# Sixteen layer normalisations of a transformer block move from VectorE to ScalarE

## The chip, the cores and the metric

One Trainium2 chip, eight cores, each running the same program on its own share of the data, with no exchange between them. The metric is the device time of the slowest core in microseconds, the median of the runs.

## The reference

Two layers on x of 2 x 1024 x 256, with a context of 2 x 64 x 256. Each of four sub-layers adds its result to x; before the first three x is normalised (mean and variance over the 256 features, eps 1e-5), before the fourth by its root mean square:

```python
x = x + xattn0(layernorm(x), ctx, Wq, Wk, Wv, Wo, bo)   # 8 heads of 64, softmax, keys in 4 windows
x = x + ffn0(layernorm(x), W1, b1, W2, b2)              # linear, one pair of weights for each 256 tokens
x = x + xattn1(layernorm(x), ctx, ctx, Wq, Wk, Wv, Wo)  # 16 heads of 16, sigmoid of the scores
x = x + ffn1(layernorm(x), gamma_x, gamma_slot, slots, w1, w2)  # soft mixture over 1024 slots, gelu
```

The fourth takes the normalised x, scales it by its norm, and multiplies by gamma. The kernel folds this into one scale per token: the deviation from the mean over a root of the variance, with a floor.

## The kernel before

A core holds one batch row of 1024 tokens in `xs` (128 partitions, eight tiles of 256 features) and works in four groups g = 0 to 3 of 256 tokens (two tiles). Each group goes through four chains, A (first attention), B (linear ffn), C (second attention) and D (the mixture). Every chain begins with the same normalisation, so there are sixteen of them, named here by chain and group, A.0 to D.3:

- `stats` (line 678) and `aggr` (688) on VectorE: mean and variance of each tile, into the small tiles `bn` and `mv`.
- `rstd` (445) on GpSimd: variance plus eps, then the power -0.5 on 128x2 (line 451), into `rs`; it raises the semaphore `rs_ready` by 1.
- `normed` (705) on VectorE: for each of the two tiles one instruction, subtract the mean and multiply by `rs` (line 710), from `xs` into `lnx`, 128x256 in fp32. It raises `ln_ready` twice.
- `xT` (922) on TensorE: four transposes of `lnx` into PSUM (line 933); the step `xT_out` splits them, the high part on ScalarE (a copy rounded to fp32r, line 515), the low part on VectorE (line 676).
- In chain D the step `normed_out` also keeps the normalised tokens themselves as a high part (ScalarE, `xn_hi`, 604) and a low part (GpSimd, `xn_lo`, 470).

Nearly every product is done three times with high and low parts (`split3`, lines 289 to 293). Groups overlap: while one group is in chain D, the next is in C or B. After the last group come the logits of all 1024 slots against all tokens (`L_part`, `L`), exponentials, transposes, the slots' inputs (`S`), the expert's two layers (`hidden`, `expert`) and `combine`.

The order of the work is written out by hand in `ORDER` (line 50). It is one list of steps; each engine walks it and issues the steps for which it has a function, in that order, so each engine's queue is in the order of the list, and a wait in a step holds every later step of that engine. SP, the DMA queue, walks it too: it issues the loads of the ffn weights `w12r` behind `fuse`, after all first loads (lines 348 to 364), the last of which is the 1 MB tile `slot_s` (line 364), and the moves of `kw` and `q_stack`.

Steps that the prediction names, beside the normalisations: `fuse` (TensorE, line 1048: products of the two ffn weight matrices), `squares` (ScalarE, 566: sums of squares of `slot_s`, waits for its landing), `softmax` (ScalarE, 538; behind the one of group 3 stands a small sigmoid, line 667, that brings the table load forward), `ffn` (TensorE, 1061), `attend` (1038), `sig` and `sig_out` (TensorE 1090 and ScalarE 593: scores of the second attention and their sigmoid; a `sig` waits until the sigmoid of the one two before it is done, line 1104), `val` (1115) and `val_out` (ScalarE's `o_hi` 600, VectorE's `o_lo` 834), `proj` (1130, waits for `o_lo`), `query` (1077), and `proj_out`, the residual on VectorE (720).

Of the kernel before, what the change touches and what calls it, by code (L numbers as in the profile page):

```python
# [50 lines left out]
warm keys keys_out stats.A.0 aggr.A.0 rstd.A.0 values normed.A.0 fuse.0.0 heads_k values_out stats.A.1 aggr.A.1 heads_k_out bias.0.0  # L51
fuse.0.1 xT.A.0 xT_out.A.0 rstd.A.1 heads_v normed.A.1 scores.0 heads_v_out scores_max.0 bias.0.1 fuse.0.2 bias.0.2 scores_out.0
bias.0.3 bias_sum.0.0 bias_sum.0.1 stats.A.2 xT.A.1 fuse.0.3 aggr.A.2 stats.A.3 softmax.0 softmax_sum.0 xT_out.A.1 softmax_rec.0
heads_v_lo rstd.A.2 zsplit.0 l1_keys softmax_out.0 probsT.0 csplit.0 scores.1 probsT_out.0 wqo attend.0 fuse.1.0 normed.A.2
scores_max.1 scores_out.1 fuse.1.1 attend_out.0 softmax.1 xT.A.2 aggr.A.3 bias.1.0 bias.1.1 bias.1.2 bias.1.3 stats.B.0 aggr.B.0
squares.0 softmax_sum.1 l1_keys_out softmax_rec.1 softmax_out.1 xT_out.A.2 fuse.1.2 squares.1 probsT.1 scores.2 rstd.A.3 rstd.B.0
normed.B.0 probsT_out.1 xT.B.0 scores_max.2 scores_out.2 softmax.2 normed.A.3 softmax_sum.2 attend.1 fuse.1.3 xT_out.B.0
attend_out.1 stats.B.1 wqo_lo se_scale xT.A.3 softmax_rec.2 xT_out.A.3 ffn.0 aggr.B.1 bias_sum.1.0 rstd.B.1 l1_values ffn_out.0
scores.3 csplit.1 softmax_out.2 stats.C.0 probsT.2 l1_values_out probsT_out.2 fuse.2.0 scores_max.3 se.0 aggr.C.0 scores_out.3
softmax.3 normed.B.1 attend.2 rstd.C.0 normed.C.0 softmax_sum.3 xT.C.0 softmax_rec.3 attend_out.2 xT_out.C.0 softmax_out.3 se_out.0  # L60
bias_sum.1.1 bias.2.0 xT.B.1 query.0 probsT.3 zsplit.1 xT_out.B.1 se.1 bias.2.1 se_out.1 stats.B.2 bias.2.2 ffn.1 ffn_out.1 se.2
query_out.0 bias.2.3 bias_sum.2.0 stats.C.1 probsT_out.3 fuse.2.1 fuse.2.2 aggr.C.1 rstd.C.1 aggr.B.2 rstd.B.2 fuse.2.3 se_out.2
# [1260 lines left out]
```

## Time and profile before

| | |
|---|---|
| median of 3 runs | 240.16 us (237.97 to 241.01) |
| profiled execution, its slowest core (core 7) | span 240.2 us, from first to last instruction |
| spans of its eight cores | 229.5 to 240.2 us |
| TensorE busy | 212.2 us, 88% |
| VectorE busy | 141.1 us, 59% |
| ScalarE busy | 100.7 us, 42% |
| GpSimd busy | 83.3 us, 35% |

The profiled execution has its own time; the metric is the slowest core's, and the span of that core stands for it. The table of cores shows the spans, the page one core's busy shares and forty slices. A timeline row has the start, the duration, the engine, the line, the instruction with its output and inputs, and in brackets how long the engine sat idle before it and what released it. DVE is VectorE, ACT ScalarE, POOL GpSimd, PE TensorE, PEld its weight loads, and PEclk the share of full speed granted to TensorE.

### The profile page before, as it was taken

The numbers are of one execution on the slowest core, as the hardware profiler recorded it, in microseconds if no ns is written. First come the engines' busy times: TensorE is split into PE (matmuls) and PEld (weight loads), VectorE is DVE, ScalarE is ACT, GpSimd is POOL, SyncE is SP. The second block draws the span as 40 slices with busy tenths as digits, with TensorE's granted clock in tenths as the row PEclk, the third lists the DMA queues.
The fourth block names the chain that finished last, engine by engine and source line by source line (L and its number), as shares of the span: only waits on it lengthen the run. The fifth ranks groups of instructions, "written<-read, shape, count | busy, mean of one in ns | idle before, by whom it ended". The sixth has DMA issues, their size and how long they took to land.

```text
span 240.2 us, 3927 instructions; the slowest of 8 cores (229.5 to 240.2 us)
## 1 busy us (share of the span) xinstructions
PE 212.2 (88%) x1536; PEld 194.7 (81%) x1536; DVE 141.1 (59%) x269; ACT 100.7 (42%) x177; POOL 83.3 (35%) x92
## 2 busy tenths in 40 slices
PE   8564996909877999999998999999999999999995
PEld 8453775808767999788868887999999999999995
DVE  0022398526996686977768345464788548284611
ACT  2000205064133335446753695977567172242300
POOL 2011479766858499844553200000001052000000
PEclk9755899995996799999999999999999999999999
DMA  5988899898440042305003100000000000000001
GB/s 119 265 185 232 185 242 280 201 255 239 103 119 4 1 104 62 96 3 176 3 0 111 68 0 3 0 0 3 0 0 4 0 3 0 0 3 0 4 0 44
DMA packets 13413, 18.71 MB, mean 78 GB/s; under 512 B 1105, under 2 KB 7889, under 8 KB 13394
## 3 DMA queue, kind: packets, MB, share of 16 engines
q1 hardware_dynamic: 12178, 16.75, 26.5%
q10 hardware_dynamic: 1216, 1.70, 2.8%
q8 instruction: 12, 0.20, 0.4%
q14 instruction: 7, 0.06, 0.1%
HBM read 16.23 MB, written 0.26 MB: 69 GB/s over the span
## 4 chain that ended last, share of the span: by engine, by line
PE 46%; DVE 17%; SPq 12%; ACT 9%; DMA 9%; issue 4%; POOL 2%; DVEq 0%; ACTq 0%
PE psum L291 13%; PE psum L293 12%; PE psum L292 12%; DMA slot_s<-in_slot 9%; SPq L337 6%; SPq L346 4%; ACT ef L612 4%; DVE e_lo L676 3%; DVE small L844 3%; PE psum L1056 3%; DVE top L879 2%; DVE lnB L710 2%; POOL small L451 2%; SPq L363 1%; PE psum L933 1%
## 5 line engine op out<-in xcount | busy, mean ns | idle before, releaser
L1056 PE MATMUL psum<-w12r 128*128 128x256 f32 x128 | 31.9, 398 | 4.4 <-DMA w12r<-in_fw 4.4
L1056 PEld LDWEIGHTS psum<-w12r 128*128 128x128 f32 x128 | 24.5, 200 | 8.1 <-DMA w12r<-in_fw 4.6
L485 POOL TENSOR_TENSOR w_lo<-w_f,w_hi 128x512 fp32r<-128x512 f32 x4 | 5.1, 1294 | 52.0 <-ACT w_hi L515 52.0
L428 POOL TENSOR_TENSOR prod<-w12r,pack 128x512 f32<-128x512 f32 x16 | 16.5, 1045 | 10.8 <-DMA w12r<-in_fw 10.1
L686 DVE BATCH_NORM_STATS2 small<-xs 128x6 f32<-128x256 f32 x32 | 11.9, 414 | 13.0 <-DMA xs<-in_x 12.8
L291 PE MATMUL psum<-e_lo,xn_hi 128*128 128x256 f32 x64 | 18.3, 287 | 0.0
L291 PE MATMUL psum<-w_lo,h_hi 128*128 128x256 f32 x64 | 18.3, 286 | 0.0
L291 PE MATMUL psum<-slT_lo,w_hi 128*128 128x256 f32 x64 | 18.3, 285 | 0.0
L293 PE MATMUL psum<-slT_hi,w_hi 128*128 128x256 f32 x64 | 18.1, 283 | 0.0
L292 PE MATMUL psum<-slT_hi,w_lo 128*128 128x256 f32 x64 | 18.1, 283 | 0.0
L293 PE MATMUL psum<-w_hi,h_hi 128*128 128x256 f32 x64 | 18.1, 283 | 0.0
L292 PE MATMUL psum<-e_hi,xn_lo 128*128 128x256 f32 x64 | 18.1, 283 | 0.0
L292 PE MATMUL psum<-w_hi,h_lo 128*128 128x256 f32 x64 | 18.1, 283 | 0.0
L293 PE MATMUL psum<-e_hi,xn_hi 128*128 128x256 f32 x64 | 18.1, 283 | 0.0
L642 ACT ACTIVATE hf<-psum 128x512 f32<-128x512 f32 x16 | 9.6, 597 | 15.2 <-PE psum L293 15.2
L291 PE MATMUL psum<-xTD_lo,se_hi 128*128 128x256 f32 (+1 forms) x44 | 15.3, 349 | 0.2 <-DVE e_lo L676 0.2
L293 PE MATMUL psum<-xTD_hi,se_hi 128*128 128x256 f32 (+1 forms) x44 | 14.6, 332 | 0.0
L292 PE MATMUL psum<-xTD_hi,se_lo 128*128 128x256 f32 (+1 forms) x44 | 14.6, 332 | 0.0
L451 POOL TENSOR_TENSOR small<-small 128x2 f32<-128x2 f32 x16 | 11.7, 728 | 6.3 <-DVE small L703 5.3
L676 DVE TENSOR_TENSOR e_lo<-psum,e_hi 128x1024 fp32r<-128x1024 f32 x8 | 9.6, 1220 | 7.1 <-ACT e_hi L515 7.1
L867 DVE CAST h_hi<-hf 128x512 fp32r<-128x512 f32 x16 | 7.7, 483 | 10.2 <-ACT hf L642 10.0
L612 ACT ACTIVATE ef<-psum,small 128x1024 f32<-128x1024 f32 x8 | 8.9, 1116 | 10.3 <-DVE small L844 10.3
...
## 6 DMA issues: line engine op xcount, KB each, us to landing
...
```

The source lines that it names most:

```text
L291: nc.tensor.matmul(outp, lhs[0], rhs[1], start=start, stop=False, skip_group_check=True)
L292: nc.tensor.matmul(outp, lhs[1], rhs[0], start=False, stop=False, skip_group_check=True)
L293: return nc.tensor.matmul(outp, lhs[0], rhs[0], start=False, stop=stop, skip_group_check=True)
L337: sp.dma_start(w12r[g % 2][:, :].rearrange("p (w n) -> p w n", w=2)[:, :, part], fw[g, :, :, part]).then_inc(in_w[g % 2][k], 16)
L346: sp.dma_start(xsv[:, 2 * g:2 * g + 2], xv[:, 2 * g:2 * g + 2]).then_inc(in_x[g], 16)
L428: g_.tensor_tensor(v3(prod), v3(w2g), packs["b1"][:, g * OC + 2 * k:g * OC + 2 * k + 2].unsqueeze(2).to_broadcast([P, 2, D]), ALU.mult).th ...
L451: g_.tensor_tensor(sc["rs" + ch], sc["ve" + ch], sc["mhalf"][:, 0:2], ALU.pow).then_inc(rs_ready[ch], 1)
L612: a_.activation(ef[m % 3][:, :], pair(("L", m)), ACT.Exp, bias=sc["ncol"][:, m:m + 1], accum_out=sc["zcol"][:, m:m + 1]).then_inc(l_exp, 1)
L642: a_.activation(hf[j % 2][:, :], bank[4 + j % 2], ACT.Gelu).then_inc(g_act, 1)
L676: v_.tensor_tensor(dst, src, f(hi), ALU.subtract).then_inc(done, 1)
L686: v_.bn_stats(sc["bn" + ch][:, 6 * u:6 * u + 6], xs[:, (2 * g + u) * D:(2 * g + u + 1) * D]).then_inc(bn_done[ch], 1)
L1056: last = mm(bank[5][:, m * D:(m + 1) * D], w1g[:, c * D + m * P:c * D + (m + 1) * P], w2g[:, c * D:(c + 1) * D], start=c == 0 and m == 0, ...
```

## The change

ScalarE computes each normalised tile as scale times x plus bias, with scale and bias from memory, one value for each partition. The scale is `rs`; the bias is minus the mean times `rs`, in a new small tile `nb`, and VectorE computes it for both tiles of a group in one instruction on 128x2, in a new step `offset` that stands in the list directly ahead of every `normed`. `rs_ready` now goes up by 2 for each group: once by GpSimd's power, once by `offset`. `normed` is a step of ScalarE in its place and no longer of VectorE. ScalarE's former `normed`, the high part in chain D, is named `normed_D` and stays at `normed_out`. Apart from the sixteen new words the list is as before.

```diff
@@ in ORDER, at each of sixteen places @@
-... normed.A.0 ...
+... offset.A.0 normed.A.0 ...
@@ block.scalar @@
             def normed(ch, g):
+                act.wait_ge(rs_ready[ch], 2 * g + 2)
+                if ch == "D" and g >= 1:
+                    act.wait_ge(xn_lod, g)
+                if g >= 1:
+                    act.wait_ge(xT_psum, XT_TURN[ch, g - 1] + 1)
+                for u in range(2):
+                    a_.activation(lnx[ch][:, u * D:(u + 1) * D], xs[:, (2 * g + u) * D:(2 * g + u + 1) * D], ACT.Identity,
+                                  bias=sc["nb" + ch][:, u:u + 1], scale=sc["rs" + ch][:, u:u + 1]).then_inc(ln_ready[ch], 1)
+
+            def normed_D(ch, g):
                 act.wait_ge(ln_ready["D"], 2 * g + 2)
                 copy(xn_hi[:, g * 2 * D:(g + 1) * 2 * D], lnx["D"][:, :], xn_hid)
@@ block.vector @@
-            def normed(ch, g):
-                dve.wait_ge(rs_ready[ch], g + 1)
-                if ch == "D" and g >= 1:
-                    dve.wait_ge(xn_lod, g)
-                for u in range(2):
-                    v_.tensor_scalar(lnx[ch][:, u * D:(u + 1) * D], xs[:, (2 * g + u) * D:(2 * g + u + 1) * D],
-                                     sc["mv" + ch][:, 2 * u:2 * u + 1], sc["rs" + ch][:, u:u + 1],
-                                     ALU.subtract, ALU.mult).then_inc(ln_ready[ch], 1)
+            def offset(ch, g):
+
+                dve.wait_ge(rs_ready[ch], 2 * g + 1)
+                v_.scalar_tensor_tensor(out=sc["nb" + ch], in0=sc["mv" + ch][:, 0:3:2], scalar=-1.0, in1=sc["rs" + ch],
+                                        op0=ALU.mult, op1=ALU.mult).then_inc(rs_ready[ch], 1)
```

The places in the list that matter to the prediction, after the change (steps of other engines left out where marked):

```
... scores_out.2 softmax.2 offset.A.3 normed.A.3 softmax_sum.2 attend.1 fuse.1.3 xT_out.B.0 ... xT.A.3 ... ffn.0 ...
... scores_out.3 softmax.3 offset.B.1 normed.B.1 attend.2 rstd.C.0 offset.C.0 normed.C.0 softmax_sum.3 xT.C.0 ...
... sig_out.0.3 val.0.0 rstd.C.2 offset.C.2 normed.C.2 rstd.B.3 xT.C.2 sig.1.0 offset.B.3 normed.B.3 xT_out.C.2 val.0.1 ... sig_out.1.0 val_out.0.1 xT_out.B.3 proj.0 ...
... sig_out.2.0 sig.2.1 stats.C.3 aggr.C.3 rstd.C.3 offset.D.0 normed.D.0 val.1.1 offset.C.3 normed.C.3 sig_out.2.1 normed_out.D.0 val_out.1.1 sig.2.2 sig_out.2.2 sig.2.3 sig_out.2.3 xT.C.3 xT.D.0 xT_out.C.3 proj.1 ...
... rstd.D.3 xT_out.D.2 L_part.2.0 offset.D.3 normed.D.3 normed_out.D.3 xT.D.3 ...
```

## Rows read from the trace of the kernel before

**Rows 1.** Table of cores: us from first to last instruction, mean granted clock

```profile
core 7: 240.2 us, clock 0.936
...
core 1: 229.5 us, clock 0.961
```

**Rows 2.** Chain that ended last, core 7 (start, us, what); then ScalarE's timeline, core 1

```profile
30.93 20.52 DMA slot_s<-in_slot
...
42.01 0.42 ACT L569 ACTIVATE sq<-slot_s 128x256 f32<-128x256 f32 x1 [1.43 <-DMA slot_s<-in_slot]
```

**Rows 3.** Page's 40 slices of 6 us, clock in tenths; one window (clock after POOL)

```profile
PEclk9755899995996799999999999999999999999999
...
78.00:79.00 1.00, 1.00 (x6) 1.00 (x6) 0.00 (x0) 0.06 (x1) 0.92 (x2) 0.50 0.00 0
```

**Rows 4.** Windows 0 to 140 us, line 710 alone; line 710's durations, ns min/median/max

```profile
sum 140.00, DVE 24.73; mean DVE 12.36
...
L710 DVE TENSOR_SCALAR lnB<-xs,small x8: 404/653/2462, 55.1 to 101.0; 128x256 f32<-128x256 f32 x8
```

**Rows 5.** Groups by line and form: count, busy us, mean ns of one, idle before

```profile
L703 DVE TENSOR_TENSOR small<-small 128x2 f32<-128x2 f32 x4 | 0.6, 161 | 0.1
...
L515 ACT ACTIVATE z_hi<-z 128x256 fp32r<-128x256 f32 x4 | 1.7, 414 | 0.0
...
L575 ACT ACTIVATE se_hi<-psum,small 128x512 fp32r<-128x512 f32 x4 | 2.7, 687 | 5.8 <-PE psum L1014 5.7
...
L515 ACT ACTIVATE c_hi<-psum 128x512 fp32r<-128x512 f32 x4 | 2.4, 591 | 0.0
...
L612 ACT ACTIVATE ef<-psum,small 128x1024 f32<-128x1024 f32 x8 | 8.9, 1116 | 10.3 <-DVE small L844 10.3
...
L515 ACT ACTIVATE e_hi<-psum 128x1024 fp32r<-128x1024 f32 x8 | 7.9, 1015 | 0.9 <-PE psum L1176 0.9
```

**Rows 6.** Timeline around A.3: start, us, engine, line, instruction, idle before and releaser

```profile
58.08 3.80 POOL L468 TENSOR_TENSOR slot_s<-slot_s,small 128x1024 f32<-128x1024 f32 x2
...
58.88 3.15 DVE L710 TENSOR_SCALAR lnA<-xs,small 128x256 f32<-128x256 f32 x2
...
60.00 1.90 PE L1056 MATMUL psum<-w12r 128*128 128x256 f32 x8
...
63.21 0.36 PE L291 MATMUL psum<-c_lo,xT_hiB 128*128 128x256 f32 x1 [0.47 <-DVE xT_loB L676]
```

**Rows 7.** Timeline around C.0

```profile
69.51 0.81 POOL L451 TENSOR_TENSOR small<-small 128x2 f32<-128x2 f32 x1
...
69.90 1.28 ACT L667 ACT_TABLE_LOAD   x1
...
71.19 0.20 ACT L667 ACTIVATE small<-ones 128x1 f32<-128x1 f32 x1
...
72.57 0.66 PE L933 MATMUL psum<-pack,lnC 128*128 128x128 f32 x4 [1.93 <-DVE lnC L710]
```

**Rows 8.** Timeline around C.2 and B.3

```profile
98.79 0.60 ACT L598 ACTIVATE sig<-psum 128x512 f32<-128x512 f32 x1 [1.38 <-PE psum L1111]
...
99.26 0.66 PE L933 MATMUL psum<-pack,lnC 128*128 128x128 f32 x4
...
103.72 0.39 PE L291 MATMUL psum<-wqo_lo,o_hi 128*128 128x256 f32 x1 [0.54 <-DVE o_lo L676]
```

**Rows 9.** Timeline around D.0 and C.3

```profile
111.01 1.31 ACT L598 ACTIVATE sig<-psum 128x512 f32<-128x512 f32 x2 [0.88 <-PE psum L293]
...
113.01 0.28 PE L291 MATMUL psum<-q_lo,kz_hi 128*128 128x256 f32 x1
...
114.52 0.36 PE L291 MATMUL psum<-wqo_lo,o_hi 128*128 128x256 f32 x1
```

**Rows 10.** Timeline around D.3

```profile
131.83 0.74 DVE L710 TENSOR_SCALAR lnD<-xs,small 128x256 f32<-128x256 f32 x2 [0.21 <-POOL small L451]
...
132.62 0.66 PE L933 MATMUL psum<-pack,lnD 128*128 128x128 f32 x4 [0.56 <-DVE lnD L710]
```

More of the change, by code:

```diff
@@ L50 @@
 ORDER = """
[L51 to L62, printed above, removed]
@@ L63 @@
-normed.C.1 xT.C.1 normed.B.2 bias_sum.2.1 attend.3 xT_out.C.1 se.3 attend_out.3 xT.B.2 query.1 csplit.2 se_out.3 bias.3.0 xT_out.B.2
-sig.0.0 fuse.3.0 stats.B.3 zsplit.2 ffn.2 sig_out.0.0 query_out.1 ffn_out.2 aggr.B.3 stats.C.2 aggr.C.2 spread_keys bias.3.1 sig.0.1
-bias.3.2 bias.3.3 fuse.3.1 sig_out.0.1 sig.0.2 sig_out.0.2 fuse.3.2 sig.0.3 sig_out.0.3 val.0.0 rstd.C.2 normed.C.2 rstd.B.3 xT.C.2
-sig.1.0 normed.B.3 xT_out.C.2 val.0.1 bias_sum.3.0 fuse.3.3 xT.B.3 sig_out.1.0 val_out.0.1 xT_out.B.3 proj.0 proj_out.0 sig.1.1
@@ L75 @@
[L75 to L77 removed]
+warm keys keys_out stats.A.0 aggr.A.0 rstd.A.0 values offset.A.0 normed.A.0 fuse.0.0 heads_k values_out stats.A.1 aggr.A.1
@@ new lines @@
+heads_k_out bias.0.0 fuse.0.1 xT.A.0 xT_out.A.0 rstd.A.1 heads_v offset.A.1 normed.A.1 scores.0 heads_v_out scores_max.0
+bias.0.1 fuse.0.2 bias.0.2 scores_out.0 bias.0.3 bias_sum.0.0 bias_sum.0.1 stats.A.2 xT.A.1 fuse.0.3 aggr.A.2 stats.A.3
+softmax.0 softmax_sum.0 xT_out.A.1 softmax_rec.0 heads_v_lo rstd.A.2 zsplit.0 l1_keys softmax_out.0 probsT.0 csplit.0
+scores.1 probsT_out.0 wqo attend.0 fuse.1.0 offset.A.2 normed.A.2 scores_max.1 scores_out.1 fuse.1.1 attend_out.0 softmax.1
+xT.A.2 aggr.A.3 bias.1.0 bias.1.1 bias.1.2 bias.1.3 stats.B.0 aggr.B.0 squares.0 softmax_sum.1 l1_keys_out softmax_rec.1
@@ new lines @@
+softmax_out.1 xT_out.A.2 fuse.1.2 squares.1 probsT.1 scores.2 rstd.A.3 rstd.B.0 offset.B.0 normed.B.0 probsT_out.1 xT.B.0
+scores_max.2 scores_out.2 softmax.2 offset.A.3 normed.A.3 softmax_sum.2 attend.1 fuse.1.3 xT_out.B.0 attend_out.1 stats.B.1
+wqo_lo se_scale xT.A.3 softmax_rec.2 xT_out.A.3 ffn.0 aggr.B.1 bias_sum.1.0 rstd.B.1 l1_values ffn_out.0 scores.3 csplit.1
+softmax_out.2 stats.C.0 probsT.2 l1_values_out probsT_out.2 fuse.2.0 scores_max.3 se.0 aggr.C.0 scores_out.3 softmax.3
+offset.B.1 normed.B.1 attend.2 rstd.C.0 offset.C.0 normed.C.0 softmax_sum.3 xT.C.0 softmax_rec.3 attend_out.2 xT_out.C.0
@@ new lines @@
+softmax_out.3 se_out.0 bias_sum.1.1 bias.2.0 xT.B.1 query.0 probsT.3 zsplit.1 xT_out.B.1 se.1 bias.2.1 se_out.1 stats.B.2
+bias.2.2 ffn.1 ffn_out.1 se.2 query_out.0 bias.2.3 bias_sum.2.0 stats.C.1 probsT_out.3 fuse.2.1 fuse.2.2 aggr.C.1 rstd.C.1
+aggr.B.2 rstd.B.2 fuse.2.3 se_out.2 offset.C.1 normed.C.1 xT.C.1 offset.B.2 normed.B.2 bias_sum.2.1 attend.3 xT_out.C.1 se.3
+attend_out.3 xT.B.2 query.1 csplit.2 se_out.3 bias.3.0 xT_out.B.2 sig.0.0 fuse.3.0 stats.B.3 zsplit.2 ffn.2 sig_out.0.0
+query_out.1 ffn_out.2 aggr.B.3 stats.C.2 aggr.C.2 spread_keys bias.3.1 sig.0.1 bias.3.2 bias.3.3 fuse.3.1 sig_out.0.1 sig.0.2
@@ L83 @@
+hidden.3.1 hidden_out.3.1 own_sumT expert_out.2.3 hidden.3.2 hidden_out.3.2 hidden.3.3 expert.3.0 own_sumT_out expert.3.1
+expert.3.2 hidden_out.3.3 expert.3.3 combine.0 expert_out.3.3 combine.1 combine.2 combine.3 finish
 """
```

35 lines of the change are left out of this document (18 added, 17 removed).

## The prediction, made before the changed kernel ran

> **What bounds the kernel now.** I read the table of cores first: the time is that of core 7, 240.2 us, while core 1 needs 229.5 [rows 1]. The chain of core 7 says why: ScalarE starts the squares of slot_s at 51.5, when a transfer of 20.52 us issued at 30.93 has landed; on core 1 the same instruction starts at 42.01 [rows 2]. From there both cores need about the same, 240.2 - 51.5 = 188.7 and 229.5 - 42.0 = 187.5 us. So what counts is the slowest core's time behind the landing of slot_s. Of that, the page's slices show the granted clock low in two places behind that landing, at 54 to 60 and 72 to 84 us, and near full from there on [rows 3]. TensorE's waits behind 51.5 us are few and short, and I went through them one by one in the timeline. All sixteen normalisations lie ahead of 133 us; the rest of the kernel only shifts with what they leave behind.
>
> **What the change removes.** 32 VectorE instructions, 24.7 us in all [rows 4]. Of these only 32 x 0.40 = 13 us are work by the shortest one of B's eight; the rest is excess that shows where GpSimd is in a long instruction: two take 3.15 us at 58.88 while GpSimd runs 3.80 us from 58.08 [rows 4, 6]. The Trainium skill, "SBUF — State Buffer", the part on the shared port pair, says that VectorE in a two-port mode and GpSimd lock one pair for a whole instruction, and that ScalarE has ports of its own; the trace agrees with 3.15 us for two against 0.40 for one. By that rule alone the change would be a gain, which is the first rival.
>
> **What it adds.** Ahead of each normalisation there is a VectorE instruction on 128x2 (some 0.16 us, as the other one of that size [rows 5]) and one more hop, so ScalarE can start about 0.20 us after GpSimd's power. ScalarE gets 32 activations of 128x256 out of SBUF with scale and bias in memory. The trace has none. A plain one takes 0.414; a scale in memory makes 687 out of 591 ns (+0.10); one with a bias in memory takes 1116 where a copy of that size takes 1015 (+0.10) [rows 5]. I take 0.60, the second starting 0.48 after the first as neighbours overlap by about 0.12, so 1.08 us a pair. Bounds: 0.414 each (a pair 0.73) if memory operands cost nothing here, 0.70 each (a pair 1.3) if they cost double. On ScalarE that is 16 x 1.08 = 17 us more, and on its queue everything behind a normalisation waits for it: that is the new wait of this change, and each place below asks what stands behind it. The waits of the next group's statistics for the tile's release now end on ScalarE; they come microseconds after it everywhere, worth 0. No DMA is issued or moved, and SP's and GpSimd's queues keep their order.
>
> **Ahead of 51.5 us.** Four normalisations lie there or just at it (A.0 to A.2, and B.0 next). VectorE is relieved, TensorE gets its softmax earlier, and all of it then stands before the squares of slot_s. Worth 0; if slot_s landed some 5 us earlier this cover would be gone and the earlier softmax worth up to 2 us. The transfer was issued at 30.93 behind others on SP, none of which waits for a normalisation. Loads issued earlier behind it could share its bandwidth: I bound that at -1 to +1 us.
>
> **A.3, at 59 us.** VectorE is held for 3.15 us, and the first ffn starts at 63.21. With VectorE free, ScalarE does softmax, the pair (59.4 to 60.5) and xT_hi of B.0 (to 61.1), VectorE the low part to 61.8. TensorE is through its fuse at 60.00 + 1.90 = 61.90 [rows 6], transposes for 0.45 and starts ffn at 62.4: **0.8 us earlier**.
>
> **C.0, at 70 us, gives that back.** Before, GpSimd's power ends at 69.51 + 0.81, VectorE is held, and TensorE transposes at 72.57 after 1.93 idle. Now ScalarE is needed, and at that place its queue holds a table load (69.90, 1.28 us) and a small activation, then B.1, then C.0 [rows 7]. All 0.8 earlier: load and activation to 70.5, B.1 to 71.5, C.0 to 72.6. TensorE transposes at 72.6, as before: **0.0**, though it now idles 2.8 us instead of 1.9. With the bounds of a pair, -0.6 to +0.5. The skill's page "ScalarE: Activation LUTs", section "What ACT_TABLE_LOAD costs", adds 1.38 us of drain to a load; here the next activation starts at 71.19, 0.01 after the load, so I leave it out. With it this term would be +1.4.
>
> **C.1 and B.2, 85 to 88 us:** TensorE is busy throughout, ScalarE idle, both pairs are ready before their turn. 0; without that cover, a pair each.
>
> **C.2 and B.3, at 98 us.** C.2 was normalised on VectorE at 97.6; on ScalarE it stands behind the sigmoid that starts at 98.79, so it runs 99.3 to 100.4 and TensorE transposes at 100.4 instead of 99.26: 1.14 late. B.3 follows, then the copies; VectorE is no longer held for 3.8 us, so the 0.54 us that proj.0 waited for o_lo [rows 8] goes, and TensorE's own order is late next. Net **+0.6** (0.25 to 1.0).
>
> **D.0 and C.3, at 111 us, the dearest place.** Both pairs now stand between two sigmoids of ScalarE's queue. The first starts at 111.01; D.0 from 111.5, C.3 from 112.6 (its power ends at 112.3), to 113.7. The second sigmoid, before at 111.7, runs 113.6 to 114.2. Then xn_hi and o_hi, to 115.2, VectorE's o_lo to 115.9. TensorE's last sigmoid product of this group, at 113.01 before, waits till 114.2, and proj.1, at 114.52 before, starts when o_lo is done, 115.95: **+1.4** (0.7 to 2.0) [rows 9].
>
> **D.1, at 120 us.** The pair runs 120.6 to 121.65, sigmoid 3.0 after it to 122.2; TensorE is in proj.2 until 122.0 and waits for a later sigmoid that is as late as before. 0, up to +0.4.
>
> **D.2 and D.3.** D.2's bias stands behind xT_lo on VectorE; transposes some 0.3 late, hidden by the wait for D.3. D.3: power, bias, ScalarE at 132.05 instead of VectorE at 131.83, ends 133.15, and TensorE, which waited until 132.62 already [rows 10], starts then: **+0.5** (0.2 to 0.9).
>
> **Sum.** The profiled execution: span 240.2, within 0.1 of the median of the three runs, 240.16. 240.2 + 0.0 + 0.6 + 1.4 + 0.5 = **242.7 us**, +1.0%. With all low bounds -0.6 + 0.25 + 0.7 + 0.2 = +0.55, with all high ones 0.5 + 1.0 + 0.4 + 2.0 + 0.9 = +4.8.
>
> **The rivals.**
> (a) Faster: VectorE's stalls were the bound. Place: C.0. If the pair of C.0 were ready before TensorE is free at 69.8, the gain of 0.8 stays, the idle 1.93 goes, and with it the fall of the clock: it stands at 0.50 at 78 us [rows 3] and returned near 80.4, so about 6 us ran at the lower level, 3 us lost. 240.2 - 0.8 - 1.9 - 3.0 + 2.5 = 237.0 with the later terms, 234.5 without. For it: the idle is put down to VectorE. Against it: ScalarE's queue, where load and B.1 stand in front; it decides for gain only if both pairs and the load took under 1 us together. 7%.
> (b) Memory operands cost nothing, a pair is 0.73: +0.55, 240.8. For it: nothing in the trace shows both operands in one instruction. 17%.
> (c) The clock falls more. Core 7 idled 1.9 and 1.0 us close together at 70 to 75 and fell to 1.2 GHz [rows 3]; core 1 has a mean clock of 0.961 against 0.936 [rows 1], so the fall isn't the same on every core. With 2.8 idle the fall can come earlier, last longer or strike where it didn't, and the new 1.2 us gaps at 100 and 113 could add one: +3 us over the forecast, 245.7. Against: core 7 had the fall already. 16%.
> (d) It doesn't do what it says: the function used needs a table of its own, and every change of it costs a load of 1.28 us [rows 7], some 15 places with two each, 38 us: 280. The skill ("ScalarE: Activation LUTs", "Table sets: the hidden batching unit") has identity in every set. The squares and copies between exponentials here cost no load. 2%.
> The forecast itself has 58%.
>
> **How the numbers follow.** Predicted 242.7. The runs before spread from 238.0 to 241.0 by the landing of slot_s, so +-1.5 around any case. Low end 238.8: (b) less its spread, leaving out most of (a). High end 246.3: (c) plus a little, leaving (d) and the worst of (c). 2% is 4.8 us, about what a measurement can tell. Faster than 235.4: 5%, (a) without later terms. Slower than 245.0: (c) mostly, (d), and the worst sums of the forecast: 0.21. Within: 0.74.
>
> **What would show it.** Activations of the new line near 0.60 us, 32 of them, six table loads as now. At C.0 TensorE idle near 2.8 us, released by ScalarE. In D.0/C.3 ScalarE without a gap from sigmoid 2.0 to o_hi, proj.1 about 1.4 us later relative to the squares. The span behind the squares of slot_s near 191.2 instead of 188.7. I am wrong if that number is below 188, if C.0's transposes follow attend.2 with under 1 us between, or if the clock near 78 us stays up.

## The result, and the profile after

| | before | after |
|---|---|---|
| median of all runs, us | 239.46 (5 runs, 237.97 to 241.01) | 246.61 (5 runs, 244.79 to 258.52) |
| runs after that the ratio counts | | three: 244.79, 245.57, 246.81 |
| ratio to before | | 1.026, 95% interval 1.018 to 1.035 |
| profiled execution: slowest core's span | 240.2 [rows 1] | 242.7 |

The change costs 2.6%, some 6.3 us on 239.5; forecast were 2.5 us. Two of the five runs after (246.61 and 258.52) were in a slower state of the chip, in which the cores of one die take longer at a lower granted clock, so the ratio compares the other three, with a median of 245.57, with the runs before. The time of the profiled execution after is 244.79, 2.1 us above its longest span. The interval reaches from below 2% to above it, so "slower" is shown and "slower by over 2%" only likely.

The table of cores of the kernel after, first, slowest and fastest:

```profile
core 6: 242.7 us, clock 0.930
...
core 0: 232.7 us, clock 0.956
```

The spans differ by when `slot_s` lands, as before [rows 1, 2]. So each core is measured from its own squares, and cut where TensorE begins the transposes of a group. The groups by line and form, core 6, give the new instructions (count, busy us, mean ns, idle before):

```profile
L721 DVE SCALAR_TENSOR_TENSOR small<-small 128x2 f32<-128x2 f32 x16 | 9.8, 611 | 5.6 <-POOL small L454 5.5
...
L614 ACT ACTIVATE lnC<-xs,small 128x256 f32<-128x256 f32 x8 | 4.3, 589 | 2.8 <-DVE small L721 2.8
```

Line 614 is the normalisation on ScalarE (the row is that of chain C): 0.59 us where 0.60 was taken. The profile has six table loads in both kernels, so the new function brings none. Line 721 is the bias on VectorE, and here the first surprise stands: 16 instructions on 128x2 need 9.8 us. The view of that line gives their spread:

```profile
L721 DVE SCALAR_TENSOR_TENSOR small<-small x16: 129/163/2301, 15.2 to 133.8; 128x2 f32<-128x2 f32 x16
```

The median is the 0.16 us that was taken, the longest 2.30. On all eight cores the same four of the sixteen take 1.22 to 2.31 us: those of C.0, B.2, B.3 and D.1. That of A.3 takes 1.05 to 1.83 on four cores, 0.64 on one and 0.15 to 0.24 on three. TensorE's waits on core 6 from 48 to 140 us (total, times, longest):

```profile
PE psum L943 <- ACT lnC L614: 4.0, 2, 2.8
...
PE psum L294 <- ACT sig L601: 2.2, 2, 1.2
PE psum L294 <- DVE xT_loC L689: 1.5, 2, 1.0
...
PE psum L943 <- ACT lnD L614: 0.8, 1, 0.8
```

Before, C.0 cost 1.93, C.2 none and D.3 0.56 [rows 7, 8, 10]. The change by stage, worked out from the starts of squares, exponential of `softmax.3` (exp) and transposes, each the mean of eight cores; the kernel before has two profiles, the second from experiment 11:

| us | squares to exp | exp to C.0 | C.0 to C.1 | C.1 to C.2 | C.2 to C.3 | C.3 to D.0 | D.0 to D.1 | D.1 to D.2 | D.2 to D.3 | D.3 to end | all |
|---|---|---|---|---|---|---|---|---|---|---|---|
| before | 17.97 | 3.10 | 12.68 | 12.42 | 14.47 | 0.43 | 11.46 | 3.05 | 4.03 | 107.6 | 187.2 |
| before, again | 17.82 | 3.10 | 13.44 | 12.36 | 14.46 | 0.43 | 11.46 | 3.05 | 4.03 | 107.5 | 187.7 |
| after | 18.29 | 3.95 | 13.61 | 14.44 | 14.94 | 0.44 | 12.49 | 3.31 | 4.35 | 107.6 | 193.4 |

After less the mean of both before is +5.9 us: +0.4, +0.85, +0.55, +2.05, +0.5, 0, +1.0, +0.25, +0.3, 0. Apart from the first and the third column every value is the same on all cores within 0.3 us (D.0 to D.1: one core of each profile before is at 11.9 instead of 11.4), and so are the differences. The first varies from 15.3 to 19.0 on the sixteen cores of before and from 17.3 to 19.4 after: +0.4 there can't be told from its spread. The third is the clock's: it is 11.8 us where the granted clock stays at 1.00, and 13.1 to 14.5 where it falls to 0.50 for a while.

**C.0.** Timeline of core 6 after:

```profile
68.31 1.28 ACT L680 ACT_TABLE_LOAD   x1
...
68.61 1.27 POOL L441 TENSOR_TENSOR prod<-prod 128x512 f32<-128x512 f32 x1
...
68.68 1.22 DVE L721 SCALAR_TENSOR_TENSOR small<-small 128x2 f32<-128x2 f32 x1 [0.77 <-POOL small L454]
...
69.71 1.08 ACT L614 ACTIVATE lnB<-xs,small 128x256 f32<-128x256 f32 x2
...
70.70 1.08 ACT L614 ACTIVATE lnC<-xs,small 128x256 f32<-128x256 f32 x2
71.83 0.66 PE L943 MATMUL psum<-pack,lnC 128*128 128x128 f32 x4 [2.77 <-ACT lnC L614]
```

Load, B.1, C.0, transposes: the order and the idle time of 2.8 us are those of the forecast. The bias of C.0 needs 1.22 us beside GpSimd's 1.27, but is done at 69.90, before ScalarE wants it at 70.70.

**B.2.** The place that the forecast put at 0:

```profile
84.37 1.27 POOL L441 TENSOR_TENSOR prod<-prod 128x512 f32<-128x512 f32 x1
84.43 1.22 DVE L721 SCALAR_TENSOR_TENSOR small<-small 128x2 f32<-128x2 f32 x1 [0.84 <-POOL small L454]
...
85.69 1.09 ACT L614 ACTIVATE lnB<-xs,small 128x256 f32<-128x256 f32 x2 [0.97 <-DVE small L721]
...
86.68 0.57 ACT L518 ACTIVATE xT_hiC<-psum 128x512 fp32r<-128x512 f32 x1
...
88.04 0.39 PE L294 MATMUL psum<-xT_loC,wqo_hi 128*128 128x256 f32 x1 [0.55 <-DVE xT_loC L689]
```

ScalarE was idle, as the forecast says, but it waited for the bias, and behind the pair of B.2 in its queue stands the copy `xT_hi` of C.1, which VectorE and then `query.1` need. Before, `query.1` began 0.43 us behind the start of B.2's transposes and waited for nothing, now it begins 1.21 behind it. The idle time of 0.55 counts from the end of the transposes only; the delay is 0.78.

**C.2 and B.3:**

```profile
97.56 2.34 POOL L438 TENSOR_TENSOR prod<-prod 128x1024 f32<-128x1024 f32 x1
97.62 2.30 DVE L721 SCALAR_TENSOR_TENSOR small<-small 128x2 f32<-128x2 f32 x1 [0.79 <-POOL small L454]
...
98.46 1.09 ACT L614 ACTIVATE lnC<-xs,small 128x256 f32<-128x256 f32 x2
...
99.60 0.66 PE L943 MATMUL psum<-pack,lnC 128*128 128x128 f32 x4 [1.24 <-ACT lnC L614]
```

The held bias here is B.3's; C.2's was ready, and its pair stood behind the sigmoid that ends at 98.43. TensorE waits 1.24 for C.2 where it didn't wait [rows 8].

**D.0 and C.3.** The dearest place of the forecast:

```profile
110.57 0.60 ACT L601 ACTIVATE sig<-psum 128x512 f32<-128x512 f32 x1 [0.88 <-PE psum L296]
...
111.06 1.08 ACT L614 ACTIVATE lnD<-xs,small 128x256 f32<-128x256 f32 x2
...
112.04 1.08 ACT L614 ACTIVATE lnC<-xs,small 128x256 f32<-128x256 f32 x2
...
113.75 0.36 PE L294 MATMUL psum<-q_lo,kz_hi 128*128 128x256 f32 x1 [1.02 <-ACT sig L601]
```

The second sigmoid (113.03) stands behind both pairs, without a gap on ScalarE, and TensorE waits for it. From the first sigmoid to the start of `proj.1` it is 4.82 us (115.39) where it was 3.51 [rows 9].

**D.1**, the other place put at 0:

```profile
121.19 1.29 POOL L488 TENSOR_TENSOR w_lo<-w_f,w_hi 128x512 fp32r<-128x512 f32 x1
121.26 1.24 DVE L721 SCALAR_TENSOR_TENSOR small<-small 128x2 f32<-128x2 f32 x1 [0.21 <-POOL small L454]
...
122.53 1.09 ACT L614 ACTIVATE lnD<-xs,small 128x256 f32<-128x256 f32 x2 [1.81 <-DVE small L721]
...
123.53 0.57 ACT L601 ACTIVATE sig<-psum 128x512 f32<-128x512 f32 x1
...
124.24 0.36 PE L294 MATMUL psum<-q_lo,kz_hi 128*128 128x256 f32 x1 [1.17 <-ACT sig L601]
```

At C.0, B.2, B.3 and D.1 the bias starts 0.06 to 0.07 us behind the start of a GpSimd instruction and ends 0.01 to 0.02 us behind its end.

### The profile page after: what moved, and what is told of

Read it like the earlier page. It is cut to its first block, busy times and chain, and to the rows that moved or that the text cites. A ratio compares the mean times of both kernels' runs of the same rounds, so it can differ in the third digit from the quotient of the medians.

```text
span 242.7 us, 3952 instructions; the slowest of 8 cores (232.7 to 242.7 us)
## 1 busy us (share of the span) xinstructions
PE 215.0 (89%) x1536; PEld 196.2 (81%) x1536; DVE 128.4 (53%) x253; ACT 117.0 (48%) x209; POOL 82.7 (34%) x92
## 4 chain that ended last, share of the span: by engine, by line
PE 46%; DVE 15%; ACT 13%; SPq 12%; DMA 8%; issue 4%; POOL 1%; DVEq 0%; ACTq 0%
PE psum L294 13%; PE psum L296 12%; PE psum L295 12%; DMA slot_s<-in_slot 8%; SPq L340 6%; PE psum L1066 4%; ACT ef L625 3%; DVE e_lo L689 3%; SPq L349 3%; DVE small L854 3%; PE psum L943 2%; DVE top L889 2%; ACT e_hi L518 1%; POOL small L454 1%; SPq L362 1%
## 5 line engine op out<-in xcount | busy, mean ns | idle before, releaser
L1066 PE MATMUL psum<-w12r 128*128 128x256 f32 x128 | 34.3, 420 | 5.3 <-DMA w12r<-in_fw 5.3
L1066 PEld LDWEIGHTS psum<-w12r 128*128 128x128 f32 x128 | 26.1, 212 | 9.6 <-DMA w12r<-in_fw 5.5
L431 POOL TENSOR_TENSOR prod<-w12r,pack 128x512 f32<-128x512 f32 x16 | 16.3, 1040 | 11.9 <-DMA w12r<-in_fw 11.2
L699 DVE BATCH_NORM_STATS2 small<-xs 128x6 f32<-128x256 f32 x32 | 11.9, 415 | 13.3 <-DMA xs<-in_x 13.1
L294 PE MATMUL psum<-e_lo,xn_hi 128*128 128x256 f32 x64 | 18.4, 287 | 0.0
L295 PE MATMUL psum<-slT_hi,w_lo 128*128 128x256 f32 x64 | 18.1, 283 | 0.0
L296 PE MATMUL psum<-slT_hi,w_hi 128*128 128x256 f32 x64 | 18.1, 283 | 0.0
L295 PE MATMUL psum<-w_hi,h_lo 128*128 128x256 f32 x64 | 18.1, 283 | 0.0
L296 PE MATMUL psum<-w_hi,h_hi 128*128 128x256 f32 x64 | 18.1, 283 | 0.0
L295 PE MATMUL psum<-e_hi,xn_lo 128*128 128x256 f32 x64 | 18.1, 283 | 0.0
L296 PE MATMUL psum<-e_hi,xn_hi 128*128 128x256 f32 x64 | 18.1, 283 | 0.0
L294 PE MATMUL psum<-xTD_lo,se_hi 128*128 128x256 f32 (+1 forms) x44 | 15.3, 349 | 0.1
L601 ACT ACTIVATE sig<-psum 128x512 f32<-128x512 f32 x16 | 9.3, 590 | 8.0 <-PE psum L1121 6.6
L454 POOL TENSOR_TENSOR small<-small 128x2 f32<-128x2 f32 x16 | 11.4, 715 | 5.0 <-DVE small L716 4.0
## 6 DMA issues: line engine op xcount, KB each, us to landing
slot_s<-in_slot SPq DMA_DIRECT2D x1, 1024.0 KB, 19.1
```

The costliest lines, as they stand in the source:

```text
L294: nc.tensor.matmul(outp, lhs[0], rhs[1], start=start, stop=False, skip_group_check=True)
L295: nc.tensor.matmul(outp, lhs[1], rhs[0], start=False, stop=False, skip_group_check=True)
L296: return nc.tensor.matmul(outp, lhs[0], rhs[0], start=False, stop=stop, skip_group_check=True)
L431: g_.tensor_tensor(v3(prod), v3(w2g), packs["b1"][:, g * OC + 2 * k:g * OC + 2 * k + 2].unsqueeze(2).to_broadcast([P, 2, D]), ALU.mult).th ...
L454: g_.tensor_tensor(sc["rs" + ch], sc["ve" + ch], sc["mhalf"][:, 0:2], ALU.pow).then_inc(rs_ready[ch], 1)
L601: a_.activation(sig[j][:, :], bank[6 + j % 2], ACT.Sigmoid, scale=DH1 ** -0.5).then_inc(s_sig, 1)
```

## The experiments

Several expectations were put on the time from the squares to the end. Its first stage, squares to exp, differs by up to 1.5 us in the mean from profile to profile (17.5 to 19.05), so the effects are read from the later stages, and that sum is given beside them.

**1. C.0 and B.1 back on VectorE.** The two `normed` and their `offset` are undone, the semaphore's counts adapted (`RS_READY`). `ON_ACT` lists the normalisations that stay on ScalarE, here all but B.1 and C.0; experiments 2, 7, 9 and 10 have the same edit with another list.

```diff
@@ block.scalar @@
             def normed(ch, g):
-                act.wait_ge(rs_ready[ch], 2 * g + 2)
+                if (ch, g) not in ON_ACT:
+                    return
+                act.wait_ge(rs_ready[ch], RS_READY[ch, g] + 1)
@@ block.vector; its body is that of the kernel before, with RS_READY @@
+            def normed(ch, g):
+                if (ch, g) in ON_ACT:
+                    return
```

> B.1 and C.0 alone go back to VectorE; the other fourteen normalisations stay on ScalarE. Measure: time from the first squares of slot_s to the core's end, mean of the eight cores, 187.2 us before and 193.4 after. Theory (ScalarE's queue at C.0, with the table load and B.1 in front, makes TensorE's idle longer, and the longer idle makes the clock fall on every core): TensorE's wait for lnC at C.0 goes from 2.8 to about 1.9 us, the way from xT_hiC of group 0 to that of group 1 is 11.7 us again on about half of the cores, and the measure is 190.5 to 191.5. Rival (the clock falls for another reason): only the 0.85 us of the wait, 192.5, with 14 us or more from group 0 to 1 on every core.

Measured: 244.79 us, ratio 1.021 (1.014 to 1.028). TensorE's wait at C.0 is 1.93 again and exp to C.0 3.10, as before, on every core: the 0.85 is ScalarE's queue. But C.0 to C.1 stays at 13.63 us in the mean, with seven of eight cores above 13, so the theory of the clock gets no support from this run. Squares to end is 192.8, near the rival's 192.5. One profile can't settle it, though, as the clock falls by chance from core to core; the table under *The clock* below takes all profiles together.

**2. D.0 and C.3 back on VectorE,** in the same way.

> D.0 and C.3 alone go back to VectorE. Theory (two pairs on ScalarE between two sigmoids hold the next sigmoid, and TensorE behind it, as the prediction has it): TensorE's wait for sig of 1.0 us in group 2 goes, the measure from squares to end falls by 1.2 to 1.6 from 193.4, to about 192.0. Rival (ScalarE's queue has slack there, the loss lies in the hop through VectorE): under 0.4 us of change.

Measured: C.2 to C.3 13.68 instead of 14.94, 1.26 less; all other fixed stages as after (14.48, 12.49, 3.31, 4.35). One run, 244.97, and squares to end 192.5. The stage is 0.8 below the 14.47 of before: `proj.0` begins 3.68 us behind C.2's transposes instead of 4.46, now that it doesn't wait for `o_lo` [rows 8]. So the pairs between two sigmoids cost 1.26 where 1.4 was forecast.

**3. TensorE's wait for C.0 filled.** Eleven products of a tile of ones by itself go into the bank that the transposes then overwrite; the order is unchanged.

```diff
+                if (ch, g) in (('C', 0),):
+                    pe_.wait_ge(xT_lod, n - 1)
+                    for _ in range(11):
+                        mm(xT_bank(ch, g)[:, 0:P], ones[:, :], ones[:, :], start=True, stop=True, ...)
                 pe_.wait_ge(ln_ready[ch], 2 * g + 2)
```

> The changed kernel, with 11 products of ones in TensorE's idle time ahead of the transposes of C.0, into the bank that the transposes then overwrite; some 2.4 us of work in a wait of 2.8. Theory (the clock falls because TensorE idles 2.8 and 1.0 us there): the clock stays at 1.00 up to group 1, the way from xT_hiC of group 0 to group 1 is 11.7 to 12.0 us on every core instead of 14.1 to 15.0, and the measure is 190.5 to 191.2. Rival (the fall has nothing to do with this idle time): 14 us or more as before, measure 193.4 or a little above.

Measured: 244.37 us, ratio 1.020 (1.012 to 1.029). The timeline of core 3 around C.0:

```profile
70.16 2.62 PE L937 MATMUL psum<-ones 128*128 128x128 f32 x22
73.10 0.66 PE L947 MATMUL psum<-pack,lnC 128*128 128x128 f32 x4 [0.32 <-ACT lnC L614]
75.17 0.39 PE L294 MATMUL psum<-xT_loC,wqo_hi 128*128 128x256 f32 x1 [0.98 <-DVE xT_loC L689]
```

C.0 to C.1 is 11.78 to 11.80 on all eight cores, against 13.18 to 14.33 after. So the fall behind C.0 costs 1.8 us in the changed kernel; the wait of 0.98 is still there and takes nothing down by itself. Squares to end is 192.3, short of the 190.5 to 191.2 expected, as squares to exp came out at 19.0, and the ratio's interval overlaps that of the change alone (1.018 to 1.035). In the two profiles of before, 6 of 16 cores show 11.8 and ten 13.1 to 14.5: there it costs 0.9 and 1.6 in the mean.

**4. The bias on GpSimd instead of VectorE,** as two instructions of 128x2 behind the power (two waits between them are left out here).

```diff
+                g_.tensor_scalar(sc["nb" + ch], sc["mv" + ch][:, 0:3:2], -1.0, None, ALU.mult)...
+                g_.tensor_tensor(sc["nb" + ch], sc["nb" + ch], sc["rs" + ch], ALU.mult)...
```

> The bias is computed by GpSimd right behind its power, in two instructions on 128x2, and VectorE has no part in it. Theory (the instruction on VectorE takes 0.13 to 2.3 us because it waits for GpSimd to end a long instruction, and this stall, not the hop, delays ScalarE): no activation waits for VectorE any more, TensorE's second wait for sig, 1.2 us in group 3, falls to about 0.5, B.3 comes 2 us earlier; measure 192.4 to 192.9. Rival (the stall is hidden everywhere): 193.2 to 193.7, as GpSimd's two instructions cost about as much as the hop.

Measured: 244.33 and 246.92 us, too few runs for a ratio; squares to end 192.5. Around D.1, on core 0 (ScalarE's and GpSimd's timeline):

```profile
120.72 0.20 POOL L460 TENSOR_TENSOR small<-small 128x2 f32<-128x2 f32 x1
...
120.95 1.10 ACT L620 ACTIVATE lnD<-xs,small 128x256 f32<-128x256 f32 x2 [1.03 <-POOL small L460]
121.95 0.57 ACT L607 ACTIVATE sig<-psum 128x512 f32<-128x512 f32 x1
```

ScalarE starts 0.03 after GpSimd's last step ends. D.0 to D.1 is 11.72: of the 1.03 that the change costs there, 0.77 is gone with the stall, and 0.26 stays. D.1 to D.2 is 3.05 again, as the bias of D.2 no longer stands behind `xT_lo` in VectorE's queue. But D.2 to D.3 is 4.87, 0.5 above after, for at D.3 nobody was stalled and the two instructions (0.23 and 0.21 us) only lengthen the way; C.2 to C.3 is 15.21, and C.1 to C.2 the same 14.44. Ahead of C.0 four cores need 16.54 to 16.68 from squares to exp, where the usual value of before is 17.96 to 18.00; the other four need 18.1 to 19.1. Two of the four (1 and 4) ran at a granted clock of 1.00 in this stage. So did core 0 of before, which needed 17.97 and waited 1.46 for `lnA`. The rows thus agree with some 1.4 us to be had at A.3 if nothing stalls, but on half of the cores something else takes it. Together the move gains little; the stall's price is shown at D.1.

The kernel before has a plainer witness for A.3. On core 7 of its second profile (experiment 11) VectorE's pair of A.3 began at 54.92, ahead of GpSimd's instruction on `slot_s` at 55.51:

```profile
54.92 0.73 DVE L710 TENSOR_SCALAR lnA<-xs,small 128x256 f32<-128x256 f32 x2
...
55.51 3.75 POOL L468 TENSOR_TENSOR slot_s<-slot_s,small 128x1024 f32<-128x1024 f32 x2
```

It took 0.73 us instead of 3.15 [rows 6], and squares to exp 15.30, the least of the sixteen; core 0 of the first profile, at the same granted clock of 1.00, took 17.97 with its pair held. One core by chance is no experiment, but it says that the stall did bound this stage, by more than the 0.8 us forecast.

**5. The table load behind C.0.** The small sigmoid that brings it forward stands behind `normed.C.0` instead of behind `softmax.3`.

```diff
-                if (name, *which) == ("softmax", GROUPS - 1):
+                if (name, *which) == ("normed", "C", 0):
```

> The small sigmoid and with it the table load, 1.48 us, move from behind the last softmax to behind C.0's normalisation. Theory (ScalarE's queue sets C.0's time): TensorE's wait for lnC at C.0 falls from 2.8 to about 1.3 us, the way from the exponential of group 3 to xT_hiC from 4.2 to about 2.7, but xT_hiC may then stand behind the load, whose 1.48 us start as C.0 ends: TensorE's wait for xT_loC after it rises by up to 0.8. Net from the transposes of C.0 on -1.5 + 0.8. Rival (C.0 is late because of its statistics or its bias): the wait stays at 2.4 or more.

Measured, one run: 246.55. Core 7:

```profile
69.45 1.22 DVE L721 SCALAR_TENSOR_TENSOR small<-small 128x2 f32<-128x2 f32 x1 [0.76 <-POOL small L454]
70.71 1.09 ACT L614 ACTIVATE lnC<-xs,small 128x256 f32<-128x256 f32 x2 [0.65 <-DVE small L721]
71.82 1.28 ACT L680 ACT_TABLE_LOAD   x1
71.85 0.66 PE L943 MATMUL psum<-pack,lnC 128*128 128x128 f32 x4 [2.02 <-ACT lnC L614]
...
74.58 0.58 PE L294 MATMUL psum<-xT_loC,wqo_hi 128*128 128x256 f32 x1 [1.63 <-DVE xT_loC L689]
```

The wait for C.0 falls by 0.75 (between the 1.5 expected and the rival's 0.4), since the bias, still stalled, is now what ends last. So the load is a part of the queue that makes C.0 late. But moving it gives nothing: it now delays the copy behind the transposes, and the next wait grows from 0.98 to 1.63. Exp to C.0 and C.0 to C.1 are 3.20 and 14.34, together 17.54, where after they are 17.56.

**6. No scale and no bias in the instruction:** `ACT.Identity` with both becomes a plain `ACT.Copy`. The kernel leaves out the normalisation itself; the bias is still computed and waited for.

> ScalarE's 32 new activations become plain copies of xs, without scale and bias from memory, all waits kept: the normalisation itself is left out. Theory (each operand in memory costs about 0.09 us): 0.41 instead of 0.59 us each, a pair 0.72 instead of 1.08; the wait at C.0 goes from 2.8 to about 2.1, at C.2 from 1.24 to 0.9, for the sigmoid of group 2 from 1.0 to 0.3, at D.3 from 0.8 to 0.5; in all 1.8 to 2.4 us less from C.0 on, clock aside. Rival (a pair costs its place in the queue, not its length): under 0.8 us less.

Measured: 243.09 and 243.22 us, a mean of 405 to 408 ns each by chain:

```profile
L614 ACT ACTIVATE lnC<-xs 128x256 f32<-128x256 f32 x8 | 2.9, 406 | 3.0 <-DVE small L720 3.0
```

The operands cost 0.18 us an instruction. The Trainium skill, "ScalarE: Activation LUTs", section "What ACT_TABLE_LOAD costs", gives 186 ns plus 0.833 an element for an activation without such operands, and some 93 more for each pointer operand; by these figures 256 elements make an estimate of 0.40 us without and 0.59 with both. The traces agree: 0.41 here and 0.59 after. The fixed stages fall by 0.74 (exp to C.0), 0.7, 0.37, 0.35, 0.25 and 0.15, 2.6 us in all: a pair's price comes through at every place where TensorE waits. Even free operands leave half of the loss: squares to end is 190.4, 3.0 above before.

**7. A.2 back on VectorE.** In the changed kernel its pair stands behind a copy that waits for a load (`wqo`), and on some cores TensorE waits for it, 1.4 us on core 6.

> A.2 alone goes back to VectorE. Theory (on ScalarE A.2 stands behind the copy wqo_hi, which waits for a transfer until some 2.7 us ahead of the squares; TensorE waits 1 to 5 us for it and is left with two fuse steps, at half clock, behind the squares): no core waits for lnA at A.2, and from the first squares to the transposes of C.0 every core needs at most 21.3 us (mean 22.2 in the changed kernel, 21.3 to 23.8 by core), mean 20.6 to 21.2. Rival (the spread behind the squares comes from the clock alone): mean of 22 and a spread of 2 us as before.

Measured, one run: 245.17. That wait is gone, yet squares to exp is 18.27 in the mean (17.3 to 19.8), against 18.29, and squares to C.0 22.2 as the rival has it. What varies there isn't A.2.

**8. The kernel before with its wait filled,** eight dummy products at C.0 (the edit of experiment 3 with 8 for 11), nothing else.

> The kernel before, with 8 products of ones (1.8 us) in TensorE's wait of 1.9 us ahead of C.0's transposes. Theory (that wait and the next one let the clock fall on half of the cores before, where C.0 to C.1 takes 13.1 to 14.4 us instead of 11.8): 11.8 us on all eight cores, squares to end 186.3 on all instead of 187.2 mean, time 0.992 to 1.0 of before. Rival (the dummies delay the transposes or heat nothing): 187.2 or more, ratio 1.0 to 1.005.

Measured: 238.40 us (10 runs, 237.01 to 239.50), ratio **0.991** (0.988 to 0.994). C.0 to C.1 is 11.79 to 11.80 on all cores, the later stages are those of before to 0.02 us. The fall costs a core up to 2.6 us there (14.4 against 11.8), and the time is the slowest core's: 2.2 us of it came back with no work moved at all. Squares to exp is 18.0 to 21.0 here, mean 19.05, and squares to end therefore 187.4 instead of the 186.3 expected. The edit comes behind that stage, so its spread isn't the edit's.

**9. Only A.1 and A.3 on ScalarE,** with the eight dummies, and **10.** without them.

> Only the normalisations A.1 and A.3 stand on ScalarE, the other fourteen are on VectorE as before, and eight dummy products fill TensorE's wait for C.0. My theory of the trade: a normalisation is a gain on ScalarE where VectorE is held by GpSimd and ScalarE's queue is empty, and that is A.3 alone (0.8 us of the sum). So squares to C.0 should be 0.3 to 0.8 us below that of the kernel before with dummies (22.16, least core 21.1), the step from C.0 to C.1 11.8 on every core, all later steps as before, squares to end 186.6 to 187.1, and the time against the kernel before at 0.985 to 0.991. Rival: the 0.8 us isn't there, since the bias ahead of A.3 is held by GpSimd in VectorE's place (it took 1.05 to 1.9 us there in most cores of the changed kernel): then the ratio is that of the dummies alone, 0.991, and squares to end 187.4.

> The same without the dummy products. If only the filled wait gives the gain, the step from C.0 to C.1 is 11.8 us on some cores and 13.1 to 14.4 on the others, as in the kernel before, and the ratio is 0.99 to 1.005. If A.3 ready earlier also kept the clock up, all cores would show 11.8 here too and the ratio would be that of the run with dummies.

Measured: 237.75 us, ratio 0.991 (0.988 to 0.994) with them, 239.21 us and 0.997 (0.994 to 0.999) without. The rival holds: the ratio with dummies is that of experiment 8. Without them some 0.3% (0.1 to 0.6) is left for the two normalisations. Core 3 of the first:

```profile
56.36 3.75 POOL L473 TENSOR_TENSOR slot_s<-slot_s,small 128x1024 f32<-128x1024 f32 x2
...
57.16 1.11 DVE L737 SCALAR_TENSOR_TENSOR small<-small 128x2 f32<-128x2 f32 x1
...
58.31 1.09 ACT L618 ACTIVATE lnA<-xs,small 128x256 f32<-128x256 f32 x2 [0.61 <-DVE small L737]
```

The bias is held in place of the normalisation, here 1.11 us. On seven of these sixteen cores squares to exp is 17.35 to 17.65 where on ten of sixteen before it is 17.96 to 18.0, so 0.3 to 0.6 us were there on these, inside a stage that varies by more. On two cores whose bias wasn't held (0.15 us) it is 15.6 and 16.3. Without dummies five cores have 13.3 to 14.4 from C.0 to C.1: A.3 ready earlier doesn't keep the clock up.

**11. The kernel before, profiled again.**

> The kernel before, unchanged, profiled a second time, to tell its own spread from what the change does. If the spread ahead of C.0 is the transfers' and not ScalarE's, squares to C.0 is above 22 us on some of its cores here too, as with the dummies (21.1 to 24.1), though the first profile had 20.7 to 21.3. The clock: if the fall behind a wait of 1.9 us strikes by chance, other cores than 1, 3, 4 and 7 show 13.1 to 14.4 us from C.0 to C.1; if it is fixed by the core, the same four.

Measured: the second row of the table. The clock fell on cores 0, 1, 3, 4, 5 and 7, where it had been 1, 3, 4 and 7: not fixed by the core. Squares to exp was 19.0 at most, so the late values of experiment 8 stay unexplained.

**12. All on ScalarE, wait filled, five pairs at other places** of the list.

```diff
- normed.B.1 ... normed.C.0      - sig_out.0.3 ... normed.C.2     - rstd.D.0 ... sig_out.2.0 ... offset.D.0 normed.D.0
+ normed.C.0 normed.B.1          + normed.C.2 sig_out.0.3         + rstd.D.0 offset.D.0 normed.D.0 ... sig_out.2.0
- normed.C.3 sig_out.2.1         - normed.D.1 ... sig_out.3.0
+ sig_out.2.1 normed.C.3         + sig_out.3.0 normed.D.1
```

> All sixteen normalisations on ScalarE and the dummy products at C.0, as in the run with them before, but five of them stand at other places of the list: B.1 behind C.0, C.2 ahead of the sigmoid 0.3, D.0 with its bias right behind its power (ahead of the sigmoid 2.0), C.3 behind the sigmoid 2.1, D.1 behind the sigmoid 3.0. My theory: behind the landing the change costs what stands behind a pair in ScalarE's queue, not ScalarE's time as such. Then the exponential of softmax.3 to the transposes of C.0 takes some 3.4 to 3.8 us instead of 4.2; C.0 to C.1 11.8; C.1 to C.2 about 13.2 instead of 14.4 (the wait of 1.24 gone, the one of 0.55 for xT_loC left); C.2 to C.3 13.9 to 14.5, without a wait for a sigmoid of group 2; C.3 to D.3 19.5 to 19.8 instead of 20.6; together 189 to 189.5 behind the squares and a ratio to the kernel before of 1.00 to 1.005. Rival: VectorE's stalled bias and ScalarE's load are what costs, wherever the pair stands: then C.1 to C.2 and C.3 to D.3 stay within 0.4 us of 14.4 and 20.6, and the ratio at 1.015 or above, as with the dummies alone (1.0205).

Measured: 243.02 us, ratio 1.012 (1.009 to 1.016), below the 1.020 of experiment 3, though the intervals overlap, and above the 1.00 to 1.005 expected. From exp to the end it is 172.0 us against 173.4; squares to end is 190.7. Exp to C.0 is 3.47, C.1 to C.2 13.20 to 13.22 on every core: both as expected. But C.2 to C.3 is 15.00, and D.0 to D.1 even 12.92. Core 1 shows where the rest went:

```profile
97.79 1.10 ACT L613 ACTIVATE lnC<-xs,small 128x256 f32<-128x256 f32 x2 [0.42 <-DVE small L720]
...
98.53 2.32 DVE L720 SCALAR_TENSOR_TENSOR small<-small 128x2 f32<-128x2 f32 x1 [0.78 <-POOL small L453]
...
98.79 0.57 ACT L600 ACTIVATE sig<-psum 128x512 f32<-128x512 f32 x1
...
100.89 1.09 ACT L613 ACTIVATE lnB<-xs,small 128x256 f32<-128x256 f32 x2 [1.52 <-DVE small L720]
...
104.22 0.38 PE L293 MATMUL psum<-wqo_lo,o_hi 128*128 128x256 f32 x1 [1.18 <-DVE o_lo L688]
```

With C.2 out of the sigmoid's way, B.3's stalled bias is what ends last: ScalarE idles 1.52 us for it, with the copy of C.2, the next sigmoid and `o_hi` queued behind it, and TensorE waits 1.18 for `o_lo`. At D.1 the bias is held again, and the pair now stands ahead of the sigmoid 3.1 instead of 3.0; the wait is 1.12 where it was 1.17. A wait of 0.58 for the `o_lo` of `proj.1` comes new. Both of the theories in that expectation hold in part: the place in the queue is one price and the stall another, and taking away the first lays open the second.

## Why the prediction was right and where it fell short

Right was the direction and its main mechanism: a loss, by what stands behind a pair in ScalarE's queue. The time forecast, 242.7, is 2.9 below the 245.57 of the runs that count, which is inside the range (238.8 to 246.3) near its end; the median of all five runs, 246.61, is 0.3 above it. The sum of +2.5 stands against +5.9 by stages, so the size was mostly missed, and that the time lies inside the range, whose high end rival (c) had set, is in part luck: of the 3 us that (c) added, the clock gave 0.55, and errors at other places filled the rest. Term by term:

- *An activation 0.60, a pair 1.08:* 0.59 and 1.08. Rival (b), operands free, falls by experiment 6 (0.41), and (d), a table of its own, by the six table loads of both kernels.
- *Ahead of the squares, 0:* not told apart from the spread (+0.4 between squares and exp). The waits for A.2 that appear there were removed in experiment 7 to no effect.
- *A.3, -0.8:* missed, no gain in the mean after. It was priced with the bias at 0.16 us, yet the bias runs beside the same GpSimd instruction that held the normalisation for 3.15 [rows 6] and took 0.64 to 1.83 itself on five of eight cores. That is not all: on the three cores after whose bias took 0.15 to 0.24, squares to exp was still 17.3, 18.2 and 18.4. That a stall bounds this stage is shown by one core of before (15.30 without it) and by those of experiments 4, 9 and 10; how much of the missing 0.8 is the held bias's isn't separated.
- *C.0, back to no gain, by a queue of load, B.1, C.0:* +0.85 against +0.8, idle 2.77 against 2.8. No drain shows: the load ends at 69.59 and B.1 starts at 69.71, with a small activation between. Right in size; the cause is the queue, of which the load is as much a part as B.1 (experiments 1 and 5).
- *C.1 and B.2, 0:* wrong, +0.8 (C.1 to C.2 is +2.05, of which 1.24 is the wait for C.2 and 0.78 the later start of `query.1`). The step that failed is "ScalarE idle, both pairs are ready before their turn". The pair's own users could wait; what stands behind it in the queue, `xT_hi` of C.1, could not. With the bias on GpSimd, ready 0.5 us behind the start of C.1's transposes as here, the wait is the same 0.55, so which part is the stall's and which the queue's isn't separated.
- *C.2 and B.3, 1.14 late, less 0.54 for `o_lo`, +0.6:* 1.24 less 0.78, +0.5. The 0.54 of idle time was 0.78 of delay.
- *D.0 and C.3, +1.4:* +1.26, which experiment 2 takes away. TensorE's idle time in it is 1.02, for the sigmoid.
- *D.1, 0 up to 0.4:* wrong, +1.0. The cover was argued with the pair from 120.6, and the bias kept it back 1.24 us, past the end of `proj.2`; 0.77 of 1.03 goes with the stall in experiment 4. This and C.1 with B.2 are the two largest steps that failed behind C.0.
- *D.2 and D.3, +0.5:* +0.58 in two parts, 0.26 and 0.32.
- *The clock:* rival (c), which the forecast itself put at 0, held in direction. C.0 to C.1 is +0.55 over both profiles of before. All profiles together, by how long TensorE idled ahead of C.0's transposes:

| idle ahead of C.0, us | profiles | cores with a fall | C.0 to C.1, mean |
|---|---|---|---|
| 0 to 0.32 (filled) | experiments 3, 8, 9, 12 | 0 of 32 | 11.8 |
| 1.93 | before twice, experiments 1, 10 | 22 of 32 | 13.2 |
| 2.02 to 2.04 | experiments 5, 6 | 13 of 16 | 13.6 |
| 2.77 to 2.79 | after, experiments 2, 4, 7 | 31 of 31 | 13.6 |

One core of experiment 4 idled 1.31 only and did not fall (11.85); in experiment 5 a second wait of up to 1.63 follows the first. So the longer wait does go with more falls, and the 0.4 us between 13.2 and 13.6 are most of the +0.55; experiment 1 alone, seven of eight against eight of eight, was too small to see it. Kernels with the longer wait differ in more than the wait, and why one core falls behind 1.93 us and another doesn't stays open. What is shown is that no core falls where the wait is filled.

One error stands behind 0.77 us (D.1, shown) to perhaps 1.6 (with A.3, not separated) of the 3.4 us between the sums: *the offset on VectorE taken as 0.16 us, as the other one of that size*. The row chosen for it was a mean of four instructions, 161 ns, with no stall in it [rows 5]. What the trace shows is 1.22, 2.30 and 1.24 us for two values a partition, each ending with GpSimd's instruction. The Trainium skill, "SBUF — State Buffer", section "SBUF: two separate sides", names this case: of GpSimd and a VectorE instruction in a two-port mode "or with two SBUF inputs" (the latter only against a GpSimd one that reads SBUF), the one that starts first has the shared pair of ports for its whole length, and the other waits. The bias reads the mean and `rs`, both there, so by that rule it can be held like the normalisations that go, and the traces agree: it ended 0.01 to 0.02 us behind GpSimd's each time. The forecast put the rule to the instructions that the change removes and not to the one that it adds. Here a tiny instruction waited up to 2.30 us, and it now stands ahead of a second engine, so the stall is handed on to ScalarE's whole queue. Rival (a), VectorE's stalls are the bound and go with the change, was wrong in that they didn't go; that the stall at A.3 was a bound before is what its one free core says.

Of the forecast's own signs, ScalarE ran without a gap from sigmoid 2.0 to `o_hi`, and `proj.1` came 1.3 later behind that sigmoid (1.4 said); the span behind the squares was 193.4 in the mean, not 191.2. The clock near 78 us was up on core 6 (1.00 from 78 to 80), which the forecast named as a sign of being wrong: the fall had come, but earlier, as the rows at the end show.

What stays open: the +0.4 from squares to exp and why three cores with a free bias gained nothing there, and 0.4 us or so between the stages (+5.9) and the ratio (+6.3 with 4.3 to 8.3 as its interval), which is no more than their spread.
